# A decoder layer's second centring, residuals, payloads and context pairs moved between engines

### Which function is being tuned?

```python
# x: (16, 128, 256), ctx: (16, 128, 256), all float32
def attn(x):                       # x after layernorm; 16 heads of 16
    x_conv = silu(causal_depthwise_conv(x, conv_w, conv_b))      # 4 taps
    q, k = l2norm(x @ Wq.T), l2norm(x @ Wk.T); v = x @ Wv.T      # norm per head
    bterm = sigmoid(x_conv @ Wig.T + b_ig) * k * v
    gamma = sigmoid(x_conv @ Wg.T + b_g)                         # per head
    mem = scan(m[t] = gamma[t] * m[t-1] + bterm[t])
    out = group_norm(group_norm(mem, mn_w, mn_b) * q, gn_w, gn_b)
    return (out * sigmoid(x_conv @ Wog.T + b_og)) @ Wo.T

def xattn(k, v, q):                # k = v = ctx, 16 heads of 8, channels 128, length 256
    kv = einsum('bhil,bhjl->bijhl', k, v)
    out = causal_convolution(kv, ssm_kernel) + kv * D            # along l, by FFT
    return einsum('bijhl,bhil->bjhl', out, q)

def ffn(x):                        # 32 experts, the best 4 of each token
    w = renormalised_top4(softmax(x @ router_w.T))
    return sum_e w[:, e] * (silu(x @ wg_e.T) * (x @ wu_e.T)) @ wd_e.T

x = x + attn(layernorm(x)); x = x + xattn(ctx, ctx, layernorm(x)); x = x + ffn(layernorm(x))
```

### Which lines change?

The pipeline is regrouped into 12 rounds with all of them written out. GpSimd gives its pair products to VectorE, in a layout with the pair index outermost, and the context input is laid out to match; GpSimd no longer multiplies q by the norm's weight and bias. In its place TensorE centres `mem` a second time, with the centring matrix scaled by the norm's weight (`CW`), and VectorE adds the bias and multiplies by q. The residual additions are identity matmuls into the same PSUM sums; VectorE takes its statistics from PSUM and ScalarE copies the sums to `X2`. The rank matmuls read the one-hot tensor `OH` itself, in place of its sum `sel`. There are two payload buffers, one of them in the region of the expert weights, so that 5 experts in place of 7 are loaded early. The order of the steps within each engine's round is new too; of that only the parts below are shown.

```diff
-ELOW = 7
+ELOW = 5
...
         def payload_free(engine, g):
 
-            if not (isinstance(g, int) and g == 0):
-                engine.wait_ge(scattered, landed(g - 1))
+            if g >= 2:
+                engine.wait_ge(scattered[g % 2], landed(g // 2 - 1))
+
+        def payload(g):
+
+            return (PAY0, PAY1)[g % 2]
...
-        kvp = YB[:, PAIRS:].rearrange("p (q n) -> p q n", n=NPAIR)
-        kvp_h = YB[:, PAIRS:].rearrange("p (q h n) -> p q h n", h=XH, n=NPAIR)
+        kvp = YB[:, PAIRS:].rearrange("p (n q) -> p n q", n=NPAIR)
+        kvp_h = YB[:, PAIRS:].rearrange("p (n q h) -> p q h n", h=XH, n=NPAIR)
...
-        ctxm = ctx_f[:, :].rearrange("p (q i) -> p q i", i=XD)
+        ctxm = ctx_f[:, :].rearrange("p (i q) -> p i q", i=XD)
...
+        PAY0 = high(G * TOPK * ROW).rearrange("p (q r) -> p q r", r=ROW)
...
-        place = sb("place", [P, G * TOPK], U32)
-        PAY = sb("PAY", [P, G * TOPK, ROW])
+        place = sb("place", [P, 2, G * TOPK], U32)
+        PAY1 = sb("PAY1", [P, G * TOPK, ROW])
...
 # SyncE
-            sp.dma_start(WGU[:, PART3:], w_gu[:, PART3:]).then_inc(high_in, 16)
+            sp.dma_start(WGU[:, PART3:PART4], w_gu[:, PART3:PART4]).then_inc(high_in, 16)
+            sp.wait_ge(scattered[0], landed(NG // 2 - 1))
+            sp.dma_start(WGU[:, PART4:], w_gu[:, PART4:]).then_inc(high_in, 16)
...
 # GpSimd
             def body(i):
-                if active(i, 4):
-                    aggr[2].done(pool, i - 4)
-                    norm_factors(i - 4, 2)
-                if active(i, 3):
-                    aggr[1].done(pool, i - 3)
-                    norm_factors(i - 3, 1)
-                if active(i, 2):
-                    y_mm.done(pool, i - 3, 8)
-                    ctx_in.done(pool, i - 2)
-                    pool.nop(nofuse=True)
-                    for s in range(XD):
-                        n, off = XD - s, pair_offset(s)
-                        nc.gpsimd.tensor_tensor(kvp[:, :, off:off + n], ctxm[:, :, 0:n], ctxm[:, :, s:XD],
-                                                ALU.mult).then_inc(pairs.sem, 1)
                 if active(i, 0):
                     aggr[0].done(pool, i)
-                    xn_ready.done(pool, i - 1)
                     norm_factors(i, 0)
-                if active(i, 5):
-                    pay_ready.done(pool, i - 5)
-                    weight_step.done(pool, i - 5, 3)
-                    pool.nop(nofuse=True)
-                    for q in range(G * TOPK):
-                        pool.indirect_dma_start(out=xs_dram, out_offset=bass.IndirectOffsetOnAxis(place[:, q:q + 1], 0),
-                                                in_=PAY[:, q, :], in_offset=None).then_inc(scattered, 16)
-                if active(i, 1):
-                    qn_ready.done(pool, i - 1)
-                    if first(i - 1):
-                        pool.wait_ge(const_in[3], 16 * 3)
-                    pool.nop(nofuse=True)
-                    nc.gpsimd.tensor_tensor(as_tok(qw), as_tok(qn), ROWS[:, 0:1, :].to_broadcast([P, G, C]),
-                                            ALU.mult).then_inc(qw_ready.sem, 1)
-                    if first(i - 1):
-                        pool.wait_ge(const_in[3], 16 * 3)
-                    pool.nop(nofuse=True)
-                    nc.gpsimd.tensor_tensor(as_tok(qb), as_tok(qn), ROWS[:, 1:2, :].to_broadcast([P, G, C]),
-                                            ALU.mult).then_inc(qb_ready.sem, 1)
+                if active(i, 3):
+                    aggr[2].done(pool, i - 3)
+                    norm_factors(i - 3, 2)
+                if active(i, 1):
                     gam_out.done(pool, i - 1)
                     pool.nop(nofuse=True)
                     pool.memset(gam.rearrange("p (q t) -> p q t", t=T)[:, :, 0:1], 0.0).then_inc(gam_ready.sem, 1)
-
-            for i in range(5):
-                body(i)
-            with pool.Fori(5, NG) as i:
-                body(i)
-            for i in range(NG, NG + 5):
+                if active(i, 2):
+                    aggr[1].done(pool, i - 2)
+                    norm_factors(i - 2, 1)
+                if active(i, 4):
+                    pay_ready.done(pool, i - 4)
+                    place_step.done(pool, i - 4, 4)
+                    pool.nop(nofuse=True)
+                    for q in range(G * TOPK):
+                        pool.indirect_dma_start(out=xs_dram, out_offset=bass.IndirectOffsetOnAxis(place[:, (i - 4) % 2, q:q + 1], 0),
+                                                in_=payload(i - 4)[:, q, :], in_offset=None).then_inc(scattered[(i - 4) % 2], 16)
+
+            for i in range(NG + 4):
                 body(i)
...
 # TensorE
+            def plus_x2(dst, g, b):
+
+                return nc.tensor.matmul(as_tok(dst)[:, b, :], ident, X2[:, G * g + b, :], start=False, stop=True)
...
+                    cv_ready.done(pe, i - 4)
+                    oT_out.done(pe, i - 3)
                     for b in range(G):
                         for c in range(NC):
-                            last = nc.tensor.transpose(as_tok(pT)[:, b, c * P:(c + 1) * P],
-                                                       cv[:, (c * G + b) * P:(c * G + b + 1) * P], ident)
+                            nc.tensor.matmul(as_tok(pT)[:, b, c * P:(c + 1) * P], cv[:, (c * G + b) * P:(c * G + b + 1) * P], ident,
+                                             start=(c == 0), stop=False)
+                        last = plus_x2(pT, i - 4, b)
                     last.then_inc(y2_tr.sem, 1)
-                if active(i, 2):
-                    gated.done(pe, i - 2)
-                    if first(i - 2):
+                if active(i, 3):
+                    gated.done(pe, i - 3)
+                    if first(i - 3):
                         pe.wait_ge(const_in[5], 16 * 2)
-                    by_token(pM, lambda k, b: as_chan(yo)[:, k, b * T:(b + 1) * T], WO, wo_mm)
-                if active(i, 0):
-                    xn_ready.done(pe, i)
-                    ig_ready.done(pe, i - 1)
-                    if first(i):
+                    for b in range(G):
+                        for k in range(NC):
+                            nc.tensor.matmul(as_tok(pM)[:, b, :], as_chan(yo)[:, k, b * T:(b + 1) * T], WO[:, k, :],
+                                             start=(k == 0), stop=False)
+                        last = plus_x2(pM, i - 3, b)
+                    last.then_inc(wo_mm.sem, 1)
...
+                    rt.done(pe, i - 4, 4)
+                    for b in range(G):
+                        bank = ranks[:, b * E:(b + 1) * E]
+                        nc.tensor.matmul(bank, TRI[:, 1, :], cum[:, :], start=True, stop=False)
+                        for k in range(TOPK):
+                            for e_ in range(b):
+                                nc.tensor.matmul(bank, TRI[:, 1, :], OH[:, e_, k * E:(k + 1) * E], start=False, stop=False)
+                            last = nc.tensor.matmul(bank, TRI[:, 0, :], OH[:, b, k * E:(k + 1) * E], start=False, stop=(k == TOPK - 1))
+                    last.then_inc(rank_mm.sem, 1)
+                if active(i, 2):
+                    memsq.done(pe, i - 2)
+                    if first(i - 2):
+                        pe.wait_ge(cw_ready, 1)
                     for b in range(G):
                         for c in range(NC):
                             last = nc.tensor.matmul(as_tok(pM)[:, b, c * P:(c + 1) * P], as_chan(mem)[:, c, b * T:(b + 1) * T],
-                                                    center, start=True, stop=True)
-                    last.then_inc(mem_tr.sem, 1)
-                if active(i, 0):
-                    xnT_ready.done(pe, i)
-                    if first(i):
-                        pe.wait_ge(half_set, 3)
-                    if first(i):
+                                                    CW[:, c, :], start=True, stop=True)
...
 # ScalarE
+            def residual(g, src, ready):
+                nc.scalar.activation(X2[:, G * g:G * (g + 1), :], as_tok(src), ACT.Copy).then_inc(ready.sem, 1)
...
 # VectorE
+            def statistics_of(g, i, src):
+                dve.nop(nofuse=True)
+                for b in range(G):
+                    nc.vector.bn_stats(st[:, i, b, :], as_tok(src)[:, b, :]).then_inc(stats[i].sem, 1)
+                dve.wait_ge(stats[i].sem, stats[i].now(g))
+                dve.nop(nofuse=True)
+                for b in range(G):
+                    nc.vector.bn_aggr(mv[:, i, b, :], st[:, i, b, :]).then_inc(aggr[i].sem, 1)
...
+            def weigh_center():
+                dve.wait_ge(const_in[0], 16 * 2)
+                dve.wait_ge(const_in[3], 16 * 3)
+                nc.vector.tensor_tensor(CW[:, :, :], CST[:, 1:2, :].to_broadcast([P, NC, P]),
+                                        ROWS[:, 0, :].rearrange("p (c k) -> p c k", c=NC), ALU.mult).then_inc(cw_ready, 1)
...
-                if active(i, 4):
-                    y2_tr.done(dve, i - 4)
```

(155 more changed lines are left out.)

463 lines of the change are left out of this document (200 added, 263 removed).

### What did one profiled run look like?

The page is one execution under the profiler, slowest core; times in us unless marked ns, Lnnn a source line. Parts: engine busy times, 40 slices in busy tenths (PEclk is TensorE's granted clock), DMA queues, the critical chain, the costliest instruction groups (busy, mean ns, idle before and its releaser), DMA issues.

```text
span 564.4 us, 9682 instructions
## 1 busy us (share of the span) xinstructions
PE 400.2 (71%) x2195; PEld 348.8 (62%) x2196; DVE 411.4 (73%) x1044; ACT 262.8 (47%) x558; POOL 294.3 (52%) x351
## 2 busy tenths in 40 slices
PE   2678968689488684995857403099999999999500
PEld 1567857678387674874746302078888888888300
DVE  0595999999999999999998663135555555565388
ACT  2557656585575685765644422043434434333100
POOL 1361624537748748567583735526565655665500
PEclk9898979889698798897876555589999999999855
DMA  8868300000200101102001462565544444550098
GB/s 308 293 192 318 164 19 2 19 1 1 92 7 30 69 0 58 39 1 98 1 35 45 175 277 79 186 176 171 150 141 147 147 141 144 148 157 16 16 409 320
DMA packets 36031, 67.62 MB, mean 120 GB/s; under 512 B 6547, under 2 KB 27168, under 8 KB 35360
## 3 DMA queue, kind: packets, MB, share of 16 engines
q1 hardware_dynamic: 28320, 49.93, 26.6%
q0 software_dynamic: 7680, 17.33, 8.6%
HBM read 43.37 MB, written 28.05 MB: 127 GB/s over the span
## 4 chain that ended last, share of the span: by engine, by line
DVE 44%; PE 28%; issue 12%; POOL 6%; DMA 6%; SPq 2%; ACT 1%; DVEq 1%; POOLq 0%; ACTq 0%
PE pB L716 12%; PE pC L729 6%; DVE prod L976 5%; DVE WGU L1103 5%; POOL xs_scratch L481 4%; DVE prod L965 4%; DVE prod L968 3%; DVE WGU L1268 3%; PE pA L708 3%; DMA xs_scratch<-PAY,place 2%; DVE st L953 2%; POOL z_scratch L510 2%; DMA X<-in_x 2%; PE pY L724 2%; PE pY L555 2%
## 5 line engine op out<-in xcount | busy, mean ns | idle before, releaser
L510 POOL DMA_INDIRECT z_scratch<-YB,scol x96 | 94.5, 985 | 76.0 <-issue 52.2
L716 PE MATMUL pB<-WGU,YB 128*128 x384 | 99.9, 383 | 0.0
L481 POOL DMA_INDIRECT xs_scratch<-PAY,place x64 | 74.0, 1156 | 26.9 <-issue 19.3
L716 PEld LDWEIGHTS pB<-WGU,YB 128*128 128x128 f32 x384 | 73.5, 192 | 10.3 <-issue 0.4
L555 PE MATMUL pY<-YB,TOEP 128*128 128x144 f32 x256 | 64.1, 336 | 13.2 <-ACT YB L790 9.4
L1243 DVE COPY YB<-pY 128x128 f32<-128x128 f32 x96 | 28.0, 292 | 59.6 <-PE pY L724 59.4
L917 ACT ACTIVATE YB<-pB 128x128 f32<-128x128 f32 x96 | 26.7, 278 | 90.6 <-PE pB L716 90.5
L539 PE MATMUL pA<-WGU,WG 128*128 128x256 f32 x64 | 28.7, 626 | 44.2 <-DVE WGU L1150 44.2
L729 PE MATMUL pC<-WDN,YB 128*128 x192 | 57.9, 384 | 0.0
L555 PEld LDWEIGHTS pY<-YB,TOEP 128*128 128x128 f32 x256 | 46.0, 216 | 16.4 <-ACT YB L790 10.7
L470 POOL TENSOR_TENSOR YB<-ctx_f 128x512 f32<-128x512 f32 (+3 forms) x64 | 52.8, 858 | 5.3 <-PE pY L556 5.3
(11 more groups left out here) (162 smaller groups left out, 968.9 us busy)
## 6 DMA issues: line engine op xcount, KB each, us to landing
WGU<-z_scratch SPq DMA_DIRECT2D x16, 512.0 KB, 9.6
YB<-xs_scratch SPq DMA_DIRECT2D x48, 136.0 KB, 2.1
prod<-xs_scratch SPq DMA_DIRECT2D x48, 136.0 KB, 2.2
WGU<-in_w_gu SPq DMA_DIRECT2D x1, 5126.0 KB, 16.0
xs_scratch<-zeros SPq DMA_DIRECT2D x1, 4352.0 KB, 15.4
WDN<-in_w_dn SPq DMA_DIRECT2D x1, 4096.0 KB, 18.5
X<-in_x SPq DMA_DIRECT2D x8, 256.0 KB, 2.9
ctx_f<-in_ctx_t SPq DMA_DIRECT2D x8, 256.0 KB, 2.6
```

What stands on the lines that cost most here:

```text
L481: pool.indirect_dma_start(out=xs_dram, out_offset=bass.IndirectOffsetOnAxis(place[:, q:q + 1], 0), in_=PAY[:, q, :], in_offset=None).then_ ...
L510: pool.indirect_dma_start(out=z_dram, out_offset=bass.IndirectOffsetOnAxis(scol[:, u:u + 1], 0), in_=res[u % NR], in_offset=None, bounds_c ...
L716: last = nc.tensor.matmul(pB[:, (u % 2) * 512:(u % 2) * 512 + 2 * INNER], xgT[u % 2][:, k * P:(k + 1) * P], WGU_E[:, bass.ds(e * NC + k, 1 ...
```

### What were the times without the change?

| what | value |
|---|---|
| time, median of 3 runs | 562.38 us (562.24 to 564.26) |
| profiled execution | 566.37 us, span 564.4 us |
| busy in the span | PE 400.2, PEld 348.8, DVE 411.4, ACT 262.8, POOL 294.3 us |
| GpSimd's pair products, L470, 8 of each group | 52.8 us, mean 858 ns |
| GpSimd's two multiplies of q, L488 and L493 | 18.6 and 16.1 us, mean 2326 and 2007 ns |
| VectorE's residual additions, L1048 and L1026 | mean 680 and 692 ns |
| VectorE's counts, L1137 (`sel`) and L1044 (`selg`) | mean 571 and 209 ns |

### What happened to the run time?

Run time went down by 4.2%.

The kernel after takes 539.13 us (median of 4, 538.0 to 539.98) against 562.31 us (562.18 to 564.26); the ratio is 0.9579, 95% interval 0.9551 to 0.9606. The forecast was 543 us, with 525 to 560 as its range. The profiled execution of the kernel before took 566.37 us, 4 us over its median, and that of the kernel after 539.27 us, so the two traces stand 27.0 us apart (564.4 and 537.4 us) where the medians stand 23.2 us apart.

The account below looks back on a forecast made before the run. The prediction took VectorE to bound the kernel up to about 330 us. From 562.4 us it took 8 for the groups, 7 for the start and 4 for the tail, giving 543 us, range 525 to 560.

Parts of the forecast that it names:

- The bound: Up to about 330 us VectorE bounds the kernel, busy 28.55 of 30 us while TensorE is busy 25.92.
- The groups: Seven distances between successive groups' products, some 35 us each: each group about 1 us shorter, 8 us in all.
- The eight pair products: Context-pair multiplies that VectorE gains per group, 512 down to 64 elements: 3.1 us, 3.6 with something for short ones.
- The residual additions: Two additions of 512 elements per group that VectorE loses: 1.4 us.
- The start: Before group 0's products at 79 us: pipeline one stage shallower, VectorE idle some 10 us there; 7 us gained.
- The tail: Dependent steps after the groups: two payload buffers remove the wait for landed scatters and the copy; only 4 us counted.
- the last group's own chain: In the tail, from products to routing: lasts about as long as the removed wait and copy, so only 4 us counted.
- The way in which it could have become slower: VectorE waits 3 to 4 us more in each of eight rounds, stretching stays, 2 us added work: about 575 us; slower 0.10.

### Why was the prediction right, and which term was mis-sized?

**The bound.** It took VectorE for the engine that bounds the pipeline of groups. It is: from 100 to 250 us VectorE is busy 28.3 us or more of every 30, before and after, and its busy time fell from 411.4 to 383.8 us while the time fell from 562.3 to 539.1 us.

**The main cause.** The main cause of the gain is that VectorE has less to do and is no longer held up by GpSimd. Of VectorE's own rows, convolution steps fell from 804 to 477 ns, the 1024-element product sum from 1940 to 1225 ns, the last product sum from 1835 to 1125 ns, and two residual additions of about 0.68 us per group are gone. That GpSimd was what stretched them is shown by taking its multiplies away one kind at a time in the kernel before: with the pair products moved to VectorE the convolution steps took 479 ns and both sums stayed long, and with the multiplies of q left out too the sums took 1224 and 1127 ns. Putting ten multiplies per group that nobody reads back on GpSimd in the kernel after did the reverse: VectorE's own instructions were not changed, yet it was busy 51.1 us more, and the kernel went from 539.1 to 598.6 us. The work taken off VectorE and GpSimd makes up most of the gain even in the old order of steps: with the pairs moved, the two multiplies of q left out and the additions left out, the kernel took 548.8 us, 13.9 of the 23.7 us; the second payload gave about 5 us more, and new order, depth and the rest together the last 4.6 us. The Trainium skill has the rule in "SBUF — State Buffer", section "Who interferes with whom": a VectorE instruction with two SBUF inputs contends with a GpSimd instruction that reads SBUF, and the second to start waits. By that rule, the traces agree in most rows: products of two SBUF tensors grew (a 192-element one from 0.35 to 1.42 us), and a one-input reduction of 512 elements inside the same 10.74 us kept its 0.67 us. Two rows there do not follow from the number of inputs: a multiply of two 512-element tensors kept its 0.68 us, and a maximum with a constant, with one input of 32 elements, grew from 0.18 to 0.71 us.

**The groups: expected 1 us each and 8 us in all, found 18.6 us between the first and the last group's sums.** This term was mis-sized. The forecast expected 2.3 us per group back from the convolution steps and the 1024-element sum, and a little more from other rows. In steady rounds those and the last product sum gave back 4.4 us (4.89 to 2.45, 4.50 to 3.54, 2.08 to 1.12); the last product sum, worth 0.7 us in the mean, was not among the rows that the forecast named. The eight pair products were put at 3.6 us and cost 3.04, as back-to-back instructions overlap a little. With small steps of the payload back at their length, the rounds went from about 38 to 34 us; the last rounds, with less in them, gained less. In the old order and depth, with the pairs moved and the two multiplies of q and the additions left out, the same distance was already 227.8 us, 14.9 of the 18.6 us off.

**The residual additions: expected 1.4 us per group, found 0.8 at the end.** On top of the pairs moved and the two multiplies dropped, leaving the additions out took the kernel only from 555.2 to 548.8 us, 6.5 us in place of 11: VectorE's busy time fell by 9.3 us, and its waits for TensorE grew. Likewise leaving out the two multiplies cut VectorE's busy time by 14.0 us and the time by about 8.

**The start: expected 7 us from the pipeline being one stage shallower, found 5.0 us, most of it with the old depth** (group 0's last product sum starts at 81.3 us, not 86.3). In the old order and depth, with the pairs moved and the multiplies of q and the additions left out, it starts at 82.2 us already. So at most 0.9 us of the 5.0 is seen to come with the shallower pipeline; that kernel also lacks the work that TensorE and ScalarE got in exchange, and what the depth alone gives was not measured.

**The tail: expected 4 us, found 3.4 us** (39.2 to 35.8 us from group 7's product sum to the first expert matmul). With the second payload alone put back to one, the kernel took 544.9 us against 539.1, 5 to 6 us more, and this stretch 40.6 us. So the reasoning that the last group's own chain hides most of the 11 us of landing and copying (9.20 and 1.92 us) held, and the size was a little low.

**The way in which it could have become slower**, that the shallower order makes VectorE wait 3 to 4 us more in each of eight rounds, did not come about: from 100 to 250 us no new wait on VectorE is over 0.3 us. In the first and last rounds it did in small: VectorE's statistics wait 15.0 us in all for TensorE's sums in the kernel after, 4.6 us of it before 90 us and 8.3 behind 250. And TensorE is now busy 28.51 of 30 us. The 575 us given for that case does not follow from its own terms: 3 to 4 us of waits and 2 us of work in each of eight rounds are 40 to 48 us, and less the 11 us counted for start and tail they give 591 to 599 us.

The 543 us thus came out 4 us high. That it came so near is in part luck: the group term was less than half of what the traces show, 10.6 us low, and the start, 2.0 us high and laid to a cause that the runs bear out for at most 0.9 us, and the 4 us by which the traced execution of the kernel before lies over its median, stood against it. The tail was 0.6 us high. The 4.4 us per group on the long rows do not hang on that 4 us, as they are read instruction by instruction.

### What carries over to other kernels?

Before work is left on GpSimd as free, look at the rows of VectorE that overlap it in the timeline: the same instruction at two lengths, beside GpSimd multiplies and away from them, gives what the offload costs the bounding engine. Moving such work onto VectorE may then cost nothing (eight pair products per group, 3.0 us, moved at ratio 0.9999), and work that need not be done on either engine gains (8 us with the two multiplies of q left out; what they cost as matmuls on TensorE was not measured by itself). When several cuts on the bounding engine are stacked, count on a part of each only: here 14.0 us of busy time gave 8 us and 9.3 gave 6.

### What had not been expected of the hardware

**A contention that depends on the operands.** Ten GpSimd multiplies, 10.74 us, lengthened VectorE's products of two SBUF tensors up to 4.6 times (64 elements: 0.22 to 1.01 us), and a tiny maximum with a constant from 0.18 to 0.71 us, but not a reduction of 512 elements (0.67 us) nor one 512-element multiply (0.68 us). It works both ways: GpSimd's 512-element multiplies of q took 2326 and 2007 ns in the mean in the kernel before, and 1271 ns at their shortest. GpSimd's indirect DMA issues, by contrast, 0.96 to 2.00 us each, ran from 143 to 154.5 us in the kernel before beside VectorE's products of 64 to 512 elements, and these kept their lengths (0.22 us for 64 elements, 1.22 us for two of 512); a maximum with a constant in that stretch took 0.40 us in place of 0.18.

**TensorE reads the new pair layout more slowly.** In the kernel before, one head's Toeplitz matmuls started 0.42 us after those of the head before; in the kernel after, where the moving operand's inner step is 64 elements in place of 1, 0.74 us, both at granted clock 1.00. The timeline of the kernel before, and then of the kernel after:

```profile
158.96 0.41 PE L555 MATMUL pY<-YB,TOEP 128*128 128x144 f32 x2
159.21 0.34 PE L556 MATMUL pY<-YB,TOEP 128*128 128x72 f32 x2
159.38 0.46 PE L555 MATMUL pY<-YB,TOEP 128*128 128x144 f32 x2
```

```profile
204.23 0.67 PE L538 MATMUL pY<-YB,TOEP 128*128 128x144 f32 x2
204.72 0.43 PE L539 MATMUL pY<-YB,TOEP 128*128 128x72 f32 x2
204.97 0.67 PE L538 MATMUL pY<-YB,TOEP 128*128 128x144 f32 x2
```

For 16 heads that is 5.1 us of TensorE per group. Over the pipeline these matmuls are busy 141.1 us, 111.2 before, which is most of the 33.2 us that TensorE gained. The step as the cause is argued, not shown: no run changed the layout alone.

**The granted clock.** TensorE had 0.85 from 100 to 230 us in the kernel before, with 97.0 of 130 us busy, and 1.00 in the kernel after, with 123.5 of 130 us busy. With the ten useless multiplies on GpSimd, where TensorE waits up to 8.3 us at a time for VectorE, the same stretch had 0.92, with 108.2 us busy. In the old order with the pairs moved and the multiplies of q and the additions left out (548.8 us) it had 0.88, with 98.9 us busy, so the first 13.9 of the 23.7 us came with little of it. What the clock alone gave was not measured.
